# Experts with an odd and an even number share the tile of their first 64 rows in a ViT tower kernel

### Which function is being tuned?

```python
cap = int(CAP_FACTOR * B * S / E)                     # 320 rows for each of 8 experts
onehot = jax.nn.one_hot(idx, E, dtype=jnp.int32)
pos = jnp.sum(jnp.cumsum(onehot, axis=0) * onehot, axis=-1) - 1
kept = pos < cap
flat = idx * cap + jnp.minimum(pos, cap - 1)
disp = jnp.zeros((E * cap, D), t.dtype).at[flat].add(t * kept[:, None].astype(t.dtype))
ein = disp.reshape(E, cap, D)
h = jax.nn.relu(jnp.einsum('ecd,edf->ecf', ein, W1))  # D = 256, F = 1024
eout = jnp.einsum('ecf,efd->ecd', h, W2).reshape(E * cap, D)
comb = jnp.where(kept[:, None], eout[flat], t)
factor = jnp.where(kept, pmax, jnp.ones_like(pmax))
out = (comb * factor[:, None]).reshape(B, S, D)
...
h = _layernorm(h + _L0_ffn_ref(h, L0_ffn_Wr, L0_ffn_W1, L0_ffn_W2), axis=-1)
```

### Which lines change?

Experts 1 and 2, 3 and 4, 5 and 6 form pairs. Rows 0 to 63 of both experts of a pair lie in one tile of 128 rows, which is loaded once, with the rows of the odd expert. The odd expert's transposes in put both halves of this tile into the bank with the halves swapped, by a second identity matrix whose columns are turned by 64; the odd expert reads columns 64 to 383, the even one later reads columns 0 to 319, of which 0 to 63 still lie there. So the odd expert takes six transposes in and the even one four. On the way out the odd expert's sums lie in columns 0 to 319 and the even one's in 64 to 383 of a wider buffer: the odd expert turns only its two whole tiles (four transposes), the even one turns the shared tile as well (six). Residual, statistics, normalisation and scatter follow the tiles: two for an odd expert, three for an even one, all of 128 rows. Experts 0 and 7 are as before. The clearing of the spare rows now covers experts 0 and 7 alone.

```diff
@@ -57,6 +57,8 @@
     ROW = D + 2
     SLOTS = [(i, min(P, CAP - i)) for i in range(0, CAP, P)]
     NS = len(SLOTS)
+    HALF = P // 2
+    PAIRED = range(1, E - 1)
     SCALE = float(D) ** -0.5
     assert D == 2 * P and S == 2 * P and CH == 3 and F % P == 0
 
@@ -76,7 +78,8 @@
         BIAS_OUT = 64
 
 
-        ident = sb("ident", [P, P])
+        ident_wide = sb("ident_wide", [P, HALF + P])
+        ident, ident_swapped = ident_wide[:, HALF:HALF + P], ident_wide[:, 0:P]
         causal = sb("causal", [P, S])
         tri = sb("tri", [P, P], BF16)
         ones = sb("ones", [P, P], BF16)
@@ -202,13 +205,52 @@
 
         h_hi = sb("h_hi", [P, 3, CAP], F32R)
         h_lo = sb("h_lo", [P, 3, CAP], F32R)
-        sums = sb("sums", [P, DC, CAP])
+        sums = sb("sums", [P, DC, CAP + HALF])
 
         slot_index = tokens_mem[:, 8 * D:8 * D + CAP]
 
 
         def pick(b, s):
-            return sums[:, s, :] if b == B - 1 else tokens_mem[:, s * CAP:(s + 1) * CAP]
+            return sums[:, s, 0:CAP] if b == B - 1 else tokens_mem[:, s * CAP:(s + 1) * CAP]
+
+        def shares_first(e):
+            return e in PAIRED and e % 2 == 1
+
+        def tiles_of(e):
+
+            if e not in PAIRED:
+                return [(j, n) for j, (_, n) in enumerate(SLOTS)]
+            return [(1, P), (2, P)] if shares_first(e) else [(0, P), (1, P), (2, P)]
+
+        def tile_columns(e):
+
+            return slice(1, NS) if shares_first(e) else slice(0, NS)
+
+        def rows_tile(e, j):
+            return ein[:, e - 1 if e in PAIRED and e % 2 == 0 and j == 0 else e, j, :]
+
+        def tiles_ahead(e):
+            return sum(len(tiles_of(i)) for i in range(e))
+
+        def scatters_ahead(e):
+
+            return sum(len(tiles_of(i)) for i in range(e % 2, e, 2))
+
+        def sums_at(e):
+            return 0 if shares_first(e) or e not in PAIRED else HALF
+
+        def turned_at(e, j):
+            if e not in PAIRED:
+                return TURNED[j]
+            return ((6, 0), (2, 0), (2, D))[j]
+
+        def turned_from(e, j):
+            if e not in PAIRED:
+                return SLOTS[j][0]
+            return 0 if j == 0 else sums_at(e) + HALF + (j - 1) * P
+
+        def einT_at(e):
+            return HALF if shares_first(e) else 0
 
         SUM_BANKS, TURNED, LAST_BANKS = (4, 5), ((2, 0), (2, D), (6, 0)), (3, 7, 4)
         y = tokens_mem[:, 0:2 * NS * D].rearrange("p (b j d) -> p b j d", b=2, j=NS)
@@ -354,6 +396,15 @@
 
             def load_rows(e):
                 full = CAP // P
+                if e in PAIRED:
+                    sp.dma_start(ein[:, e, 1:NS, :],
+                                 dispatched[e * CAP + HALF:(e + 1) * CAP].rearrange("(j p) r -> p j r", p=P)
+                                 ).then_inc(ein_in[e], 16)
+                    if shares_first(e):
+                        sp.dma_start(ein[:, e, 0, :],
+                                     dispatched[e * CAP:(e + 2) * CAP].rearrange("(e r) d -> e r d", e=2)[:, 0:HALF, :]
+                                     ).then_inc(ein_in[e], 16)
+                    return
                 sp.dma_start(ein[:, e, 0:full, :],
                              dispatched[e * CAP:e * CAP + full * P].rearrange("(j p) r -> p j r", p=P)
                              ).then_inc(ein_in[e], 16)
@@ -415,7 +466,7 @@
                     store_lone(L)
             for i in range(2):
                 sp.wait_ge(lone_out[i], 16 * (B // 2))
-                sp.wait_ge(z_out[i], 16 * NS * (E // 2))
+                sp.wait_ge(z_out[i], 16 * scatters_ahead(E + i))
 
         @block.gpsimd
         def _(pool):
@@ -443,9 +494,11 @@
             settle()
 
             step(pool.memset(avg[:, :], 1.0 / D))
-            link(pool.memset(ident[:, :], 0.0))
+            link(pool.memset(ident_wide[:, :], 0.0))
             pool.affine_select(out=ident[:, :], in_=ident[:, :], compare_op=ALU.not_equal, fill=1.0,
                                base=0, pattern=[[-1, P]], channel_multiplier=1).then_inc(pool_const, 1)
+            step(pool.affine_select(out=ident_wide[:, 0:HALF], in_=ident_wide[:, 0:HALF], compare_op=ALU.not_equal,
+                                    fill=1.0, base=-HALF, pattern=[[-1, HALF]], channel_multiplier=1))
             link(pool.memset(blank[:, :], 0.0))
             pool.memset(blank[:, D + 1:D + 2].bitcast(U32), NOWHERE).then_inc(pool_const, 1)
             step(pool.memset(causal[:, :], 0.0))
@@ -537,7 +590,7 @@
                 pool.wait_ge(gray_ready, B)
                 pool.wait_ge(rstd_ready, L - 1)
                 full = CAP // P
-                pool.memset(ein[CAP - full * P:P, :, full, :], 0.0).then_inc(spare_rows_ready, 1)
+                pool.memset(ein[CAP - full * P:P, 0:E:E - 1, full, :], 0.0).then_inc(spare_rows_ready, 1)
                 pool.wait_ge(spare_rows_ready, 1)
 
             for i in range(B):
@@ -566,14 +619,16 @@
                 pool.wait_ge(yvar_ready, e + 1)
                 if e >= 2:
                     pool.wait_ge(z_ready, e - 1)
-                link(pool.tensor_tensor(yrstd[:, e % 2], yve[:, :], minus_half[:, 0:NS], ALU.pow))
-                pool.tensor_tensor(ynmr[:, e % 2], ynmean[:, :], yrstd[:, e % 2], ALU.mult).then_inc(yrstd_ready, 1)
+                c = tile_columns(e)
+                link(pool.tensor_tensor(yrstd[:, e % 2, c], yve[:, c], minus_half[:, c], ALU.pow))
+                pool.tensor_tensor(ynmr[:, e % 2, c], ynmean[:, c], yrstd[:, e % 2, c], ALU.mult
+                                   ).then_inc(yrstd_ready, 1)
 
             def scatter_tile(e, j):
 
-                n = SLOTS[j][1]
+                n = dict(tiles_of(e))[j]
                 pool.indirect_dma_start(
-                    out_rows, bass.IndirectOffsetOnAxis(ap=ein[0:n, e, j, D + 1:D + 2].bitcast(U32), axis=0),
+                    out_rows, bass.IndirectOffsetOnAxis(ap=rows_tile(e, j)[0:n, D + 1:D + 2].bitcast(U32), axis=0),
                     z[0:n, e % 2, j, :], None, bounds_check=T - 1, oob_is_err=False
                 ).then_inc(z_out[e % 2], 16)
 
@@ -583,7 +638,7 @@
                     for i in range(2):
                         pool.wait_ge(lone_out[i], 16 * (B // 2))
                 pool.wait_ge(z_ready, e + 1)
-                for j in range(NS):
+                for j, _ in tiles_of(e):
                     scatter_tile(e, j)
 
             for e in range(E - 2):
@@ -604,10 +659,9 @@
                 scatter_tile(E - 2 + n // NS, n % NS)
 
             pool.wait_ge(z_ready, E - 2)
-            scatter_tile(E - 3, 0)
-            scatter_tile(E - 3, 1)
+            for j, _ in tiles_of(E - 3):
+                scatter_tile(E - 3, j)
             scale_late(0)
-            scatter_tile(E - 3, 2)
             scatter_late(0)
             scatter_late(1)
             scale_late(1)
@@ -812,7 +866,8 @@
                     act.wait_ge(h_done, FC * (e - 1))
                 for c, b in enumerate((3, 7) if e else (0, 1)):
                     act.wait_ge(einT_done, DC * e + c + 1)
-                    act.activation(einT_hi[:, e % 2, c, :], bank[b][:, 0:CAP], ACT.Copy).then_inc(einT_hi_ready, 1)
+                    act.activation(einT_hi[:, e % 2, c, :], bank[b][:, einT_at(e):einT_at(e) + CAP], ACT.Copy
+                                   ).then_inc(einT_hi_ready, 1)
 
             def hidden(e, j):
                 n = FC * e + j
@@ -829,13 +884,14 @@
                         act.wait_ge(chunk_done, (DC - 1) * e + c + 1)
                     else:
                         act.wait_ge(h_used, FC * (e + 1))
-                    act.activation(sums[:, c, :], bank[SUM_BANKS[c]][:, 0:CAP], ACT.Copy).then_inc(sum_ready, 1)
+                    act.activation(sums[:, c, sums_at(e):sums_at(e) + CAP], bank[SUM_BANKS[c]][:, 0:CAP], ACT.Copy
+                                   ).then_inc(sum_ready, 1)
 
             def norm_out(e):
                 act.wait_ge(yrstd_ready, e + 1)
                 if e >= 2:
-                    act.wait_ge(z_out[e % 2], 16 * NS * (e // 2))
-                for j, (_, n) in enumerate(SLOTS):
+                    act.wait_ge(z_out[e % 2], 16 * scatters_ahead(e))
+                for j, n in tiles_of(e):
                     ins = act.activation(z[0:n, e % 2, j, :], y[0:n, e % 2, j, :], ACT.Identity,
                                          bias=ynmr[0:n, e % 2, j:j + 1], scale=yrstd[0:n, e % 2, j:j + 1])
                 ins.then_inc(z_ready, 1)
@@ -1199,7 +1255,7 @@
             def ein_t(e):
                 for c, b in enumerate((3, 7) if e else (0, 1)):
                     dve.wait_ge(einT_hi_ready, DC * e + c + 1)
-                    ins = dve.tensor_tensor(einT_lo[:, e % 2, c, :], bank[b][:, 0:CAP],
+                    ins = dve.tensor_tensor(einT_lo[:, e % 2, c, :], bank[b][:, einT_at(e):einT_at(e) + CAP],
                                             einT_hi[:, e % 2, c, :].bitcast(F32), ALU.subtract)
                     ins.then_inc(einT_ready, 1)
 
@@ -1217,32 +1273,34 @@
```

(46 more changed lines are left out.)

### What did one profiled run look like?

How to read it: one execution, slowest core, us unless ns; L and a number is a source line. 1 busy time by engine, 2 the same in 40 slices (tenths; PEclk the granted TensorE clock), 3 DMA queues, 4 the chain that set the end, 5 groups by cost and what they waited for, 6 DMA issues and landing times.

```text
span 246.7 us, 4992 instructions
## 1 busy us (share of the span) xinstructions
PE 231.8 (94%) x1670; PEld 222.6 (90%) x1670; DVE 185.3 (75%) x559; ACT 152.1 (62%) x355; POOL 99.4 (40%) x169
## 2 busy tenths in 40 slices
PE   6999999999999999878999999999999999999940
PEld 4999999999999998656999999999999999999940
DVE  6868797888878798976666787867878678789550
ACT  5337567786877787465675676575765757666100
POOL 7000227484655669448100025133261322613672
PEclk9999999999999999999999999999999999999995
DMA  5925994174796020201799929156091550100100
GB/s 163 286 87 137 254 297 140 35 230 154 231 383 231 12 82 3 84 0 48 182 348 303 372 45 332 53 172 205 5 339 53 173 200 3 47 0 24 35 4 0
DMA packets 28379, 35.48 MB, mean 144 GB/s; under 512 B 2781, under 2 KB 25292, under 8 KB 28355
## 3 DMA queue, kind: packets, MB, share of 16 engines
q1 hardware_dynamic: 26146, 31.71, 40.8%
q0 software_dynamic: 1792, 3.47, 3.9%
q10 hardware_dynamic: 416, 0.00, 0.1%
HBM read 26.97 MB, written 9.47 MB: 148 GB/s over the span
## 4 chain that ended last, share of the span: by engine, by line
PE 82%; issue 5%; DVE 4%; POOL 4%; ACT 2%; POOLq 1%; DMA 0%; DVEq 0%; ACTq 0%
PE bank L1293 15%; PE bank L1294 15%; PE bank L1295 15%; PE bank L1364 12%; PE bank L1381 5%; PE bank L1418 4%; POOL out_dram L575 3%; PE bank L1547 2%; PE bank L1434 2%; PE bank L1597 2%; PE bank L1392 1%; PE bank L1302 1%; PE bank L1436 1%; PE bank L1435 1%; PE bank L1458 1%
## 5 line engine op out<-in xcount | busy, mean ns | idle before, releaser
L1210 DVE SCALAR_TENSOR_TENSOR h_lo<-bank,h_hi 128x320 fp32r<-128x320 f32 x58 | 28.4, 490 | 26.8 <-ACT h_hi L822 24.0
L822 ACT ACTIVATE h_hi<-bank 128x320 fp32r<-128x320 f32 x58 | 25.4, 438 | 36.8 <-PE bank L1295 36.8
L1293 PE MATMUL bank<-einT_hi,w_hi 128*128 128x320 f32 x128 | 40.4, 316 | 0.5 <-DVE einT_lo L1202 0.3
L1295 PE MATMUL bank<-einT_hi,w_lo 128*128 128x320 f32 x128 | 39.6, 309 | 0.0
L575 POOL DMA_INDIRECT out_dram<-tokens_mem,images x24 | 27.8, 1157 | 29.3 <-ACT tokens_mem L839 22.2
L1294 PE MATMUL bank<-einT_lo,w_hi 128*128 128x320 f32 x128 | 39.5, 309 | 0.0
L959 DVE TENSOR_TENSOR w_lo<-w_raw,w_hi 128x1024 fp32r<-128x1024 f32 x32 | 38.9, 1215 | 0.0
L1293 PE MATMUL bank<-h_hi,w_hi 128*128 128x320 f32 x112 | 35.2, 315 | 0.1
L1294 PE MATMUL bank<-h_lo,w_hi 128*128 128x320 f32 x112 | 34.6, 309 | 0.0
L1295 PE MATMUL bank<-h_hi,w_lo 128*128 128x320 f32 x112 | 34.6, 309 | 0.0
L747 ACT ACTIVATE w_hi<-w_raw 128x1024 fp32r<-128x1024 f32 x32 | 33.7, 1053 | 0.0
(11 more groups left out here) (232 smaller groups left out, 575.4 us busy)
## 6 DMA issues: line engine op xcount, KB each, us to landing
w_raw<-in_L_ffn_W_dram SPq DMA_DIRECT2D x16, 1024.0 KB
images<-in_x_dram SPq DMA_DIRECT2D x7, 768.0 KB
dispatched<-blank SPq DMA_DIRECT2D x4, 645.0 KB, 10.0
images<-dispatched SPq DMA_DIRECT2D x9, 258.0 KB, 5.9
out_dram<-lone SPq DMA_DIRECT2D x8, 256.0 KB, 6.9
images<-in_x_dram SPq DMA_DIRECT2D x2, 384.0 KB, 4.5
images<-dispatched SPq DMA_DIRECT2D x9, 64.5 KB, 7.1
out_dram<-tokens_mem,images POOLq DMA_INDIRECT x24
```

The costliest lines, as they stand in the source:

```text
L822: act.activation(hidden_halves(n)[0], bank[n % 2][:, 0:CAP], ACT.Relu).then_inc(h_hi_ready, 1)
L1210: dve.scalar_tensor_tensor(lo, bank[n % 2][:, 0:CAP], 0.0, hi.bitcast(F32), ALU.max, ALU.subtract).then_inc(h_ready, 1)
L1293: pe.matmul(to, ah, bh, start=first, stop=False)
L1295: return pe.matmul(to, al, bh, start=False, stop=last)
```

### How fast was the old version?

| what | us |
|---|---|
| median of 3 runs | 248.19 (247.21 to 248.34) |
| the profiled execution's own time | 248.55 |
| its span | 246.7 |
| busy: TensorE matmul | 231.8 (94%) |
| busy: VectorE | 185.3 (75%) |
| busy: ScalarE | 152.1 (62%) |
| busy: GpSimd | 99.4 (40%) |

### What was predicted before the run?

The prediction took TensorE to bound the kernel where the change acts, with GpSimd counting too at the end. Fewer transposes (1.3 us) plus GpSimd's earlier root (0.3 us) gave 1.6 us, so 246.6 us, range 246.0 to 247.6 us.

### What happened to the run time?

The kernel needs nearly the same time, 0.22% less.

The changed kernel takes 247.55 us (median of 22 runs, 246.48 to 248.21), the kernel before 248.06 us in as many runs beside it: a ratio of 0.9978 with a 95% interval of 0.9967 to 0.9988, that is 0.3 to 0.8 us faster. The change is clear of noise and goes the forecast way, but it is about a third of the 1.6 us forecast. The profiled execution has a span of 245.6 us.

What follows compares the result with a forecast made beforehand.

Steps and rivals of the forecast that it cites:

- TensorE as the bound: From 170 to 223 us TensorE is always busy at full clock, so work leaving it shortens the kernel one for one.
- twelve transposes less: Three pairs: two of six transposes leave into each even expert and out of each odd one; 0.11 us each, 1.3 us.
- GpSimd's earlier root for expert 6: At the end, expert 5's scatters begin 0.5 us sooner, so GpSimd's root is less late; 0.3 us expected back.
- The left-out scatter of expert 5: Third scatter goes, some 1.3 us of GpSimd's queue, but swallowed: GpSimd idles 1.26 us before the next root.
- The loads: Row loads had no term in the sum; only a late shared tile of experts 1 and 2 was named, as a risk.
- the strongest way to a slower kernel: Shared tile of experts 1 and 2 lands after TensorE reaches its transposes at 121.39; 3 us late gives about 249.6 us.
- twice the size and second in the queue: Why the shared tile of experts 1 and 2 might land late: now twice as large and loaded second.
- The chance of 0.62 for a gain of over 0.5%: Whole kernel: 0.62 for faster by over 0.5%, 0.33 for within 0.5%, 0.05 for slower by over 0.5%.

### Why was the prediction wrong?

The main cause: the shared tile of experts 1 and 2 is loaded by one DMA whose source has the pair of experts as its outermost dimension, and in this form 129 KB landed 5.74 us after the issue. TensorE stood idle for 0.76 us before its transposes into expert 1, and with the overlap of matmuls lost at the restart (they start 0.15 us apart and last 0.31) the stretch from the matmul that counts the last picture's rows, at 108 us, up to them grew by 0.93 us, from 12.81 to 13.74. With nothing changed but the shared loads, each written as two transfers of 64 rows, the wait was gone, the stretch had its old 12.81 us, and from that count to the last matmul the kernel was 1.60 us shorter than before the change, the 1.6 us that were forecast. Its median was 245.61 us instead of 247.55; in the two profiled executions the stretch ahead of expert 1 gave 0.93 us of this, and 0.83 us came ahead of the count, in a set-up whose text is the same in both.

- TensorE as the bound, and twelve transposes less, forecast at 1.3 us: right. The stretch that holds all twelve, from the transposes into expert 1 to those into expert 7, shortened by 1.26 us, and by 1.29 with the load in two transfers, 0.11 us for each. It is the distance of matmuls in the chain that counts (six in 0.66 us), not their listed duration of 272 ns, by which twelve would have been worth 3.3 us.
- GpSimd's earlier root for expert 6, forecast at 0.3 us: right. ScalarE normalises two tiles in 1.08 us instead of three in 1.57, GpSimd waits 0.20 us for the root's input instead of coming 0.4 us late to it, TensorE's wait of 0.36 us for VectorE is gone, and the stretch from the transposes out of expert 6 to the last matmul shortened by 0.31 us.
- The left-out scatter of expert 5, forecast to be swallowed: right. GpSimd's idle time before the next root grew from 1.26 to 1.58 us.
- The loads, forecast to cost nothing: wrong, and this is the step that failed. The load of the tile that experts 1 and 2 share was named as the strongest way to a slower kernel, but the sum of 1.6 us had no term for it. It cost 0.93 us of those 1.6.
- The reason given for that risk, twice the size and second in the queue: also wrong. With the shared load first in the queue TensorE still waited, 1.15 us, and with it in two transfers, second and third in the queue, not at all. In the kernel before, 128 rows for expert 1 in two transfers left the time at 247.96 us against 247.80, a ratio of 1.0008 (0.9992 to 1.0025); the same 128 rows in one transfer with the pair outermost took 249.23 us, a ratio of 1.0057 (1.0036 to 1.0079). It is the form of the transfer that costs.
- The range, 246.0 to 247.6 us, just held the time, by luck: the wait that moved the time to its edge was no part of the sum. The chance of 0.62 for a gain of over 0.5% rested on the same sum; the gain was 0.2%.

That the form acts through the number of DMA engines is what the traces bear out. The semaphore that counts a row load's landing is updated 16 times for a load of whole tiles or of 64 rows, but three times for a load with the pair outermost, and so in all three kernels that have it; for experts 1 and 2 the last two of the updates come at 121.51 and 121.72 us. And of the row loads' packets, 47 ns each, two to four engines' worth was in progress from 120.5 to 122.5 us, after 9 to 15 in the 4 us ahead; with the load in two transfers these packets ended at 121.0, and from 116 us on only single half-microseconds fell to about four. The trace gives no engine number for a packet, so the count of two is a reading of these figures.

The Trainium skill, page "DMA: Bandwidth & Descriptors", section "Why a DMA increments its semaphore by 16 and not by 1", says that a transfer runs on the largest number of engines, up to 16, that divides the slowest dimension (of those that are not 1) of both its sides. By that rule, a source of 2 x 64 rows runs on two engines and a source of 64 rows on sixteen; the traces here agree, with three updates of the semaphore for the one and 16 for the other, and with 5.74 us to landing for the one transfer against 4.79 us for the two together. The same page of the Trainium skill, section "Queues, rings and completion order", says that completion does not follow the order of issue; the load issued 0.63 us behind the shared one and landed by about 120, ahead of it, agrees.

### What carries over to other kernels?

When a change merges loads, look at the outermost dimension of the merged transfer on both sides, not only at its bytes: here two transfers of 64 rows brought the tile 4.79 us after the first issue, and one of 2 x 64 rows after 5.74 us. A load has a date by which it must land; read from the trace how far ahead of its reader it lands today before its form or size is changed: here the last rows of expert 1 had, in the kernel before, been issued at 116.39 and had landed 4.1 us later, 0.7 us ahead of their transposes. With the shared tile in two transfers the margin was 0.08 us, so that the fix is just enough; the shared tile of experts 3 and 4, loaded in the slow form, landed 19.6 us ahead of its reader and cost nothing. And where the work removed is off the bound engine, look for the one place at which another engine was late for it: here 0.3 us came from GpSimd being done sooner, and none from its left-out scatter.

### What did the runs show of the hardware beyond this?

The first 9 us vary between executions although no kernel here touches TensorE's work there. The group of eight set-up matmuls that starts at 5.4 us took 3.51 us in the profile before and 2.71 us in that of the kernel before with 128 rows for expert 1 in two transfers, whose set-up is the same word for word; it took 3.27 us after the change and 2.44 us with the shared load in two transfers. The granted clock was full in all four, and what stood behind the group moved along: the last picture's count came at 108.41 us in the first of these profiles and at 107.49 in the second. So spans of single executions differ by 0.9 us for no reason of the change. A median of few runs can carry such a shift too: five of the six runs with the shared load in two transfers lie between 245.59 and 245.65 us, while the 22 of the changed kernel lie between 246.48 and 248.21. The stretches between marks behind the set-up are therefore the better measure of a change in the experts. What makes this group longer or shorter was not tried.
